# Value bias moved from VectorE to a mask-times-bias term added by GpSimd; weight casts moved from ScalarE to GpSimd

**Trace summary.** One profiled execution on the slowest core, in us unless ns is written; L12 is line 12 of the kernel. 1 busy time (PEld: TensorE's weight loads), 2 busy tenths in 40 slices (PEclk: granted clock), 3 DMA queues, 4 the chain that ended last, 5 costly groups with the idle time before them and its releaser, 6 DMA issues.

```text
span 758.3 us, 14800 instructions
## 1 busy us (share of the span) xinstructions
PE 679.2 (90%) x5653; PEld 408.5 (54%) x5653; DVE 553.6 (73%) x1170; ACT 447.2 (59%) x810; POOL 284.1 (37%) x234
## 2 busy tenths in 40 slices
PE   3877877777878859999999999999999999999998
PEld 2643333323333325766766676666665565666665
DVE  5579889989899747544599469946963986748654
ACT  2117799899786858755765676576463524434332
POOL 3000135445330015544487438644741533122111
PEclk9999999999899988999999999999999999999999
DMA  4722343343321022001000100010000000000000
GB/s 143 223 62 61 105 122 116 94 129 108 102 63 45 21 108 67 1 2 50 1 1 2 49 1 1 1 50 1 1 1 1 1 1 29 1 29 1 29 1 29
DMA packets 38926, 35.12 MB, mean 46 GB/s; under 512 B 6180, under 2 KB 34376, under 8 KB 38728
## 3 DMA queue, kind: packets, MB, share of 16 engines
q1 hardware_dynamic: 38856, 34.17, 14.9%
HBM read 25.49 MB, written 8.68 MB: 45 GB/s over the span
## 4 chain that ended last, share of the span: by engine, by line
PE 57%; DVE 3%; ACT 1%; issue 1%; POOL 0%; DVEq 0%; ACTq 0%; POOLq 0%
PE ps_h L1182 17%; PE ps_o L1201 17%; PE ps_h L1233 6%; PE ps_o L1262 4%; PE ps_o L1291 3%; PE ps_turn L1233 2%; PE ps_turn L1276 2%; PE ps_side L1216 1%; PE ps_turn L1283 1%; PE ps_turn L1145 1%; PE ps_o L1197 1%; POOL rstd L1942 0%; DVE w L1721 0%; DVE w L1737 0%; PE ps_side L1158 0%
## 5 line engine op out<-in xcount | busy, mean ns | idle before, releaser
L685 DVE TENSOR_REDUCE neg_max<-scores 128x2 f32<-128x512 f32 x256 | 161.8, 681 | 24.3 <-PE scores L352 23.6
L1882 POOL TENSOR_TENSOR hidden<-act_h,hidden 128x512 f16<-128x512 f32 (+1 forms) x100 | 120.3, 1203 | 119.6 <-ACT hidden L1422 119.3
L562 ACT ACTIVATE probs<-scores_t 128x512 f32<-128x512 f32 x256 | 139.3, 601 | 36.5 <-PE scores_t L368 33.6
L1201 PE MATMUL ps_o<-w,hidden 128*128 128x256 f16 x1056 | 131.6, 273 | 0.0
L1182 PE MATMUL ps_h<-x_t,w 128*128 128x512 f16 x528 | 128.3, 379 | 0.0
L1615 DVE TENSOR_TENSOR act_h<-act_h,gates 128x512 f32<-128x512 f32 x88 | 71.5, 813 | 67.6 <-ACT act_h L1411 64.8
L1201 PEld LDWEIGHTS ps_o<-w,hidden 128*128 128x128 f16 x1056 | 103.2, 98 | 24.9
L1411 ACT ACTIVATE act_h<-ps_h,b 128x512 f32<-128x512 f32 x88 | 60.8, 691 | 85.7 <-PE ps_h L1182 85.0
L400 PE MATMUL sums<-probs,v_wide 128*32 128x256 f32 x1024 | 82.6, 409 | 9.5 <-ACT probs L562 9.3
L352 PE MATMUL scores<-stack 25*128 25x256 f16 x512 | 55.7, 298 | 32.0 <-DVE neg_max L685 26.4
L1888 POOL TENSOR_TENSOR hidden<-act_h,hidden 128x512 f16<-128x512 f32 x32 | 39.8, 1243 | 115.4 <-ACT hidden L1443 115.4
(11 more groups left out here) (211 smaller groups left out, 1108.1 us busy)
## 6 DMA issues: line engine op xcount, KB each, us to landing
parts_room<-part SPq DMA_DIRECT2D x48, 128.0 KB, 2.0
stack<-parts_room SPq DMA_DIRECT2D x64, 96.0 KB
stage<-in_L_ffn_routed_w_dram SPq DMA_DIRECT2D x8, 704.0 KB, 4.3
x<-in_x_dram SPq DMA_DIRECT2D x4, 512.0 KB, 8.2
context<-in_ctx_dram SPq DMA_DIRECT2D x4, 512.0 KB, 7.0
summary<-summary_room SPq DMA_DIRECT2D x1, 2048.0 KB, 7.5
out_dram<-x SPq DMA_DIRECT2D x8, 256.0 KB, 2.2
stage<-in_L_ffn_gate_w_dram SPq DMA_DIRECT2D x4, 256.0 KB, 3.2
```

The lines of the kernel that those rows point to most:

```text
L562: act.activation(probs[:, (4 * n + g) % 3, r], scores_t[:, (16 * n + u) % 3, :].rearrange("p (s t) -> p s t", s=ST), ACT.Exp, scale=HD ** ...
L685: dve.tensor_reduce(neg_max[:, n % 2, at:at + ST], scores[:, score_bank(n, u), :].rearrange("p (s t) -> p s t", s=ST), AX.X, ALU.max, nega ...
L1201: mm = pe.matmul(ps_o[:, q // 2, q % 2, :], hidden[0:rows, n % BUFS, a, q * P:(q + 1) * P], rhs, start=(i == 0 and k == 0 and q % 2 == 0), ...
L1882: pool.tensor_tensor(hidden[0:rows, n % BUFS, 1], act_h[0:rows, n % BUFS], hidden[0:rows, n % BUFS, 0], ALU.subtract).then_inc(s["h_low"], 1)
```

**Starting point.**

| | us |
|---|---|
| median of 3 runs (range) | 760.47 (759.42 to 764.4) |
| the profiled execution, time | 760.08 |
| the profiled execution, span | 758.3 |
| PE busy, whole span | 679.2 |
| VectorE busy, whole span | 553.6 |
| ScalarE busy, whole span | 447.2 |
| GpSimd busy, whole span | 284.1 |
| 140 to 180 us: PE, VectorE, ScalarE, GpSimd busy of 40.0 | 30.56, 37.08, 36.91, 18.61 |
| 220 to 260 us: PE, VectorE, ScalarE, GpSimd busy of 40.0 | 33.59, 36.71, 30.25, 2.26 |
| VectorE adds of the value bias, L711, from 60 to 330 us (15) | 6.2 |
| ScalarE casts of weights, L578 (32) | 24.1 |
| residual adds L730, first and last start | 79.4, 276.1 |

**Task.**

```python
q = jnp.einsum('oc,bct->bot', Wq, target) + bq[None, :, None]
k = jnp.einsum('oc,bcs->bos', Wk, source) + bk[None, :, None]
v = jnp.einsum('oc,bcs->bos', Wv, source) + bv[None, :, None]
...
dot = mask * dot - (1.0 - mask) * NEG
amap = jax.nn.softmax(dot, axis=-1) * mask
out = jnp.einsum('bhts,bhds->bhdt', amap, v)
...
x = x + _L0_xattn_ref(_layernorm(x, axis=-1), ctx_2048, mask_Bx1x2048_fk1, mask_Bx1x2048_fk1, ...)
```

**Patch.** The mask row of each batch is read into all partitions (mask_wide, two buffers), GpSimd multiplies it by the value bias (one number per partition) and adds it to x (x_bias); the residual add waits for that. ScalarE copies the values without bias. GpSimd scales, casts and subtracts each weight piece in one go, one step earlier than the subtraction was. The rest of the diff drops or declares names.

```diff
@@ -119,7 +117,8 @@
         bias_turned = sb("bias_turned", [1, 2, P])
         one = sb("one", [1, 1])
         b_qk = sb("b_qk", [P, 2])
-        bv_rows = sb("bv_rows", [P, P])
+        bv_col = sb("bv_col", [P, 1])
+        mask_wide = sb("mask_wide", [P, 2, D])
         mask_rows = sb("mask_rows", [NB, D])
         penalty = sb("penalty", [NB, D], F16)
         mask_cols = sb("mask_cols", [P, ST, NB])
@@ -255,7 +248,7 @@
             for i, name in enumerate(("L0_xattn_bq", "L0_xattn_bk")):
                 sp.dma_start(bias_rows[:, i, :], dram[name].rearrange("(o d) -> o d", o=1)).then_inc(s["bias_in"], 16)
             sp.dma_start(decay[:], dram["L1_xattn_decay"].partition_broadcast(P)).then_inc(s["decay_in"], 16)
-            sp.dma_start(bv_rows[:], dram["L0_xattn_bv"].partition_broadcast(P)).then_inc(s["bv_in"], 16)
+            sp.dma_start(bv_col[:], dram["L0_xattn_bv"].rearrange("(p o) -> p o", o=1)).then_inc(s["bv_in"], 16)
             x_chunk(1)
             context_chunk(1)
             sp.wait_ge(s["penalty"], 1)
@@ -309,6 +302,10 @@
                     context_chunk(3)
                     x_chunk(2)
                     x_chunk(3)
+                if on(k):
+                    if k >= 2:
+                        sp.wait_ge(s["x_bias"], k - 1)
+                    sp.dma_start(mask_wide[:, k % 2, :], dram["mask_Bx1x2048_fk1"].rearrange("b o t -> (b o) t")[k].partition_broadcast(P)).then_inc(s[f"mask_wide{k % 2}"], 16)
                 if k == -3:
                     for i, name in enumerate(("L1_xattn_b_in", "L1_xattn_b_out")):
                         sp.dma_start(biases[:, i, :], dram[name].rearrange("(o d) -> o d", o=1)).then_inc(s["proj_bias_in"], 16)
@@ -436,6 +433,10 @@
 
             def turn_sums(n):
                 pe.wait_ge(s["sums_evac"], n + 1)
+                if n == MIDDLE_STEP:
+                    pe.wait_ge(s["mean_t"], 2)
+                if n == SUMMARY_STEP:
+                    pe.wait_ge(s["summary"], 1)
                 if n < LAST:
                     pe.wait_ge(s["v_done"], n + 2)
                 else:
@@ -562,26 +563,25 @@
                 act.activation(probs[:, (4 * n + g) % 3, r], scores_t[:, (16 * n + u) % 3, :].rearrange("p (s t) -> p s t", s=ST),
                                ACT.Exp, scale=HD ** -0.5).then_inc(s["exp"], 1)
 
+            def value_out(n):
+                act.wait_ge(s["v_mm"], n + 1)
+                if n == 0:
+                    act.wait_ge(s["wide"], 2)
+                if n >= 2:
+                    act.wait_ge(s["av_done"], 4 * (n - 2) + 4)
+                k = n - 1
+                if k == MIDDLE_STEP:
+                    act.wait_ge(s["mean_t"], 2)
+                if k == SUMMARY_STEP:
+                    act.wait_ge(s["summary"], 1)
+                dst = v_wide[:, n % 2, :, 0:HEADS * 32].rearrange("p s (h c) -> p s h c", c=32)[:, :, :, 16:16 + HD]
+                act.activation(dst, shared[:, 0, :].rearrange("p (s h d) -> p s h d", s=ST, h=HEADS), ACT.Copy).then_inc(s["v_done"], 1)
+
             def sums_out(n):
                 act.wait_ge(s["av_done"], 4 * n + 4)
                 if n > 0:
                     act.wait_ge(s["turned"], n)
                 act.activation(out_sums[:].rearrange("p g t -> p (g t)"), all_sums, ACT.Copy).then_inc(s["sums_evac"], 1)
-
-            def weights_high(i, at):
-                cuts = weight_piece(dram, w, stage, i)[1]
-                if len(cuts) == 1:
-                    src, dst, scale = cuts[0]
-                    if at == 0:
-                        act.wait_ge(s["piece_scaled"], cuts_before(i) + 1)
-                    src, dst = piece_parts(src, dst[0])[at]
-                    cast = act.activation(dst, src, ACT.Copy)
-                    if at == PIECE_PARTS - 1:
-                        cast.then_inc(s["piece_high"], 1)
-                elif at < len(cuts):
-                    src, dst, scale = cuts[at]
-                    act.wait_ge(s["piece_scaled"], cuts_before(i) + at + 1)
-                    act.activation(dst[0], src, ACT.Copy).then_inc(s["piece_high"], 1)
 
             def late(k, j):
                 if k == -2 and j in (3, 4):
@@ -612,11 +612,8 @@
                         exponent(b, 2 * i + 1)
                     if j == 4 and on(k + 6):
                         normalise(k + 6)
-                    if j in PART_SLOTS:
-                        at = PART_SLOTS.index(j)
-                        i = k - 2
-                        if 0 <= i < PIECES:
-                            weights_high(i, at)
+                    if j == 5 and on(k + 1):
+                        value_out(k + 1)
                     late(k, j)
 
             steps(step)
@@ -695,22 +692,13 @@
                 dve.scalar_tensor_tensor(out=max_part[:, 1, :], in0=turned, scalar=1.0 / MAX_UNIT, in1=max_part[:, 0, :],
                                          op0=ALU.mult, op1=ALU.subtract).then_inc(s["max_cut"], 1)
 
-            def value_out(n):
-                dve.wait_ge(s["v_mm"], n + 1)
-                if n == 0:
-                    dve.wait_ge(s["bv_in"], 16)
-                    dve.wait_ge(s["wide"], 2)
-                if n >= 2:
-                    dve.wait_ge(s["av_done"], 4 * (n - 2) + 4)
-                k = n - 1
+            def mean_out(k):
                 if k == MIDDLE_STEP:
+                    dve.wait_ge(s["v_mm"], k + 2)
                     dve.tensor_copy(middle_t[:].rearrange("p c b -> p (c b)"), shared[:, 1, 0:C * NB]).then_inc(s["mean_t"], 1)
                 if k == SUMMARY_STEP:
+                    dve.wait_ge(s["v_mm"], k + 2)
                     dve.tensor_copy(summary[:], shared[0:NB, 1, :]).then_inc(s["summary"], 1)
-                dst = v_wide[:, n % 2, :, 0:HEADS * 32].rearrange("p s (h c) -> p s h c", c=32)[:, :, :, 16:16 + HD]
-                dve.tensor_tensor(dst, shared[:, 0, :].rearrange("p (s h d) -> p s h d", s=ST, h=HEADS),
-                                  bv_rows[:].rearrange("p (h d) -> p h d", h=HEADS).unsqueeze(1).broadcast_to([P, ST, HEADS, HD]),
-                                  ALU.add).then_inc(s["v_done"], 1)
 
             def norm(n):
                 dve.wait_ge(s["turned"], n + 1)
@@ -726,6 +714,7 @@
 
             def add_out(n):
                 dve.wait_ge(s["backed"], n + 1)
+                dve.wait_ge(s["x_bias"], n + 1)
                 x = t["x"][:, n, :]
                 dve.tensor_tensor(x, shared[:, 1, :], x, ALU.add).then_inc(s["x1"], 1)
 
@@ -783,7 +772,7 @@
                     if j == 3 and on(k + 4):
                         part_low(k + 4)
                     if j == 5 and on(k + 1):
-                        value_out(k + 1)
+                        mean_out(k)
                     late(k, j)
 
             steps(step)
@@ -813,24 +802,32 @@
             pool.memset(scale_of[:, 1:2], UP * EXPERTS / P).then_inc(s["scale_of"], 1)
             pool.wait_ge(s["scale_of"], 2)
 
-            def weights_scaled(i):
+            def weights_cut(i):
                 pool.wait_ge(s[f"piece_in{i % 2}"], 16 * moves_until(i))
-                for src, dst, scale in weight_piece(dram, w, stage, i)[1]:
+                for c, (src, dst, scale) in enumerate(weight_piece(dram, w, stage, i)[1]):
                     by = scale_of[0:src.shape[0], 0:1] if scale == UP else scale_of[0:src.shape[0], 1:2]
                     if len(src.shape) == 3:
                         by = by.unsqueeze(2)
                     pool.tensor_tensor(src, src, by.broadcast_to(list(src.shape)), ALU.mult).then_inc(s["piece_scaled"], 1)
-
-            def weights_low(i):
-                for c, (src, dst, scale) in enumerate(weight_piece(dram, w, stage, i)[1]):
+                    pool.wait_ge(s["piece_scaled"], cuts_before(i) + c + 1)
+                    pool.tensor_copy(dst[0], src).then_inc(s["piece_high"], 1)
                     pool.wait_ge(s["piece_high"], cuts_before(i) + c + 1)
                     pool.tensor_tensor(dst[1], src, dst[0], ALU.subtract).then_inc(s["piece_low"], 1)
 
+            def add_bias(n):
+                pool.wait_ge(s[f"mask_wide{n % 2}"], 16 * (n // 2 + 1))
+                pool.wait_ge(s["bv_in"], 16)
+                wide = mask_wide[:, n % 2, :]
+                pool.tensor_tensor(wide, wide, bv_col[:].broadcast_to([P, D]), ALU.mult).then_inc(s["mask_bias"], 1)
+                pool.wait_ge(s["mask_bias"], n + 1)
+                pool.wait_ge(s["xn"], n + 1)
+                pool.tensor_tensor(t["x"][:, n, :], t["x"][:, n, :], wide, ALU.add).then_inc(s["x_bias"], 1)
+
             def step(k):
+                if on(k):
+                    add_bias(k)
                 if 0 <= k - 1 < PIECES:
-                    weights_scaled(k - 1)
-                if 0 <= k - 2 < PIECES:
-                    weights_low(k - 2)
+                    weights_cut(k - 1)
 
             steps(step)
 
```

More of the change, by code:

```diff
@@ L37 @@
 PIECES = 10
-PIECE_PARTS = 4
-PART_SLOTS = (0, 1, 2, 5)
 SUMS_SLOT = 6
@@ L168, in front_phase @@
```

(2 more changed lines are left out.)

**Forecast.** The prediction took VectorE to pace the attention stage, about 13.8 us per batch. Loop costs of 55, 8 and 13 us, less 1, made 75; some 5 came back, giving 830 us, range 803 to 848.

**Outcome.** Slower: a run takes 14.7% more time than it did.

The kernel takes 871.72 us (871.18 to 878.57, 3 runs) after the change, against 760.47 before: 1.147 times as long, with a 95% interval of 1.143 to 1.152. It is slower by 111 us. The profiled execution has a span of 869.9 us against 758.3, 111.6 more.

A forecast was written before the change was run, and what follows sets the result against it.

The forecast's parts named there:

- The loop that it foresaw: Attention stage: residual add waits for x_bias, next cut stands behind the add; 19.9 us per batch, 6.1 more than now.
- the leg from cut to add: On VectorE, cut's end to residual add: x_bias about 10.1 us after the cut with large pieces, 7.3 without, not within 3.6.
- Batch 9: Front-phase batch whose seven small moves go ahead of the mask row; claimed to cost about 8 us.
- the leg from add to cut: On VectorE, residual add's start to the next cut's end: 10.2 us as before, less 0.4 for the removed bias work.
- short waits for TensorE: VectorE's short waits in the attention stage were to vanish behind the new wait, giving back some 5 us.
- the work taken off would be worth 6 us: Attention stage: 0.4 us per batch off VectorE, 24.1 in all off ScalarE; alone some 6 us gained.
- GpSimd has room for the conversions: GpSimd was claimed to have room for the weight conversions moved to it; no size given.
- The other side: VectorE's and PE's queued work absorbs the late add, leaving only 6 us saved: 754 us; faster 0.02, within 1% 0.02.

**Why the prediction was wrong.**

The prediction said slower, 830 us in a range of 803 to 848; the kernel took 871.72. The loop that it foresaw did form, but its sum fell 42 us short, mostly because it left out what the new wait does to TensorE's clock.

Each turn of the front phase is counted here in two legs on VectorE: from the end of its cut of the maxima (the two instructions that split the maxima of a batch into fp16 parts) to the start of the residual add, and from that add to the end of the next cut.

**The main cause of the outcome.** The residual add on VectorE waits for a bias term whose mask row SyncE issues last in its step, behind the moves of VectorE's own results for later batches: the parts of queries and keys, and the cut of the maxima. As these are made behind the add on VectorE, this is a loop through VectorE, SyncE, the DMA and GpSimd. VectorE waits 93.2 us in front of 14 adds for it. With the same row issued at the head of the step and nothing else changed, the kernel took 760.49 us, as long as the kernel before. Behind that, the long wait leaves TensorE idle and its clock falls, and the legs from add to cut take 21.8 us more in all.

**That a loop would form, and the leg from cut to add.** The prediction put the bias term 10.1 us behind the cut with a large weight piece, and 7.3 us without one. From cut to add were measured 10.96 us on average over batches 0 to 8 (from 9.2 to 12.3) and 7.7 us over batches 10 to 13. Batch 9 was to cost 8 us more and cost 8.1. The terms inside: the row was issued 5.2 us after the cut instead of 4.2. The prediction had read 3.7 us from the end of the cut to the issue of the piece off one turn of the kernel before, and that was the shortest of nine. Already the next turn there, whose cut ends at 145.98, has 5.4 us:

```profile
151.41 0.45 SPq L302 DMA_DIRECT2D stage<-in_L_ffn_routed_w_dram  x1
```

The mean of the nine is 4.7 us before and 4.6 us after the change, so this part of the miss stood in the trace of the kernel before. The wait from the row's issue to GpSimd's start (4.2 us against about 4.4) and GpSimd (1.5 against 1.6) were as estimated. Without a piece that wait was 3.1 us, not the 2.0 of another transfer of 128 KB. The prediction's terms give this leg about 82 us of growth (9 x 6.5 + 8.4 + 4 x 3.7); it grew by 94.3, 12 us of the miss.

**The step that failed: the leg from add to cut.** The prediction kept this stretch at the 10.2 us of the kernel before, took 0.4 us off it, and let another 5 us come back from short waits for TensorE. It grew instead: the first nine batches averaged 12.5 us, against 10.6 before, and all thirteen legs together 156.7 us against 134.9. Expected were some 10 us less, measured 21.8 more; that is 32 of the 42 us, and the last two batches, 4.2 us shorter where 1 was expected, took 3 back. In batches 1 to 7 of the kernel before, the leg was 10.2 to 10.4 us and the granted clock 1.00. After the change the clock in the first eight legs was 0.81 in one of 11.7 us, 0.71 to 0.77 in those of 12.0, 0.59 to 0.63 in those of 13.0 to 13.2; ahead of the first scores of one of the latter TensorE had stood idle 8.9 us. TensorE has no more matmuls to do in it (93 to 97 records against 97 to 105) and VectorE a little less, but VectorE now waits for scores: 2.2 us and then 1.4 us in the leg of 13.15.

Three observations put this growth down to the clock. With filler matmuls put into TensorE's idle time, the legs of batches 1 to 7 lost 8 of their 14.8 us of growth, and all thirteen 7 of 21.8. Three legs there kept the clock at 1.00 behind waits of VectorE of 6.3, 4.9 and 2.6 us, and took 10.18, 10.83 and 8.51 us, where the kernel before had 10.17, 10.43 and 8.65. And in the kernel with only the weight casts moved, where nothing waits ahead of the add, one leg with the clock at 0.85 took 11.53 us, where seven others at 1.00 took 10.18 or 10.19. So the clock, at its lower level of 1.2 GHz for part of each leg, is shown as the main cause of this growth; that it is all of it rests on the three legs. The Trainium skill describes this in "TensorE: Matmul & The Clock Gate", in the section on HAM oscillation: a kernel whose bursts of matmuls are separated by waits for data throttles again in each wait and starts each burst cold. This trace agrees, with 0.63 granted in the leg behind a wait, against 1.00 in the same leg before.

**That the work taken off would be worth 6 us.** The prediction gave the 0.4 us of the bias add on VectorE as a gain in each batch. It is none: with the row issued in time a step was 13.46 us long without the bias add on VectorE, and with only the casts moved 13.47 with it. Where the add was, VectorE now waits 0.23 us for TensorE's scores, which come right behind the value projection. VectorE was busy for nearly all of the step, but at this place TensorE set the pace. Taking the casts from ScalarE did shorten every second step, which took 14.07 us before: from the second add to the ninth it is 94.2 us with the row issued in time, against 96.7. But the last seven batches take 87.0 us against 85.2 there, and from the first add to the last it is 196.4 us against 196.7, the whole kernel 760.49 us (ratio 0.997). Why the late batches give it back was not tried.

**That GpSimd has room for the conversions.** Right: with the casts alone on GpSimd the kernel took 758.97 us.

**The other side**, that queued work of VectorE and TensorE would cover the late add (754 us), did not come about: behind a cut that ends at 122.68, VectorE works on until 126.05 and TensorE until 126.5, and then VectorE stands idle until the add at 134.31 and TensorE until 135.39.

**What to carry to other kernels.**

Before putting a wait in front of an instruction, follow what feeds it through every queue in program order, the DMA issuer's too. Here a transfer that needed nothing of the same step stood at the end of a list behind transfers that depended on VectorE, and the same instruction at the head of the list costs nothing; the Trainium skill has the rule in "DMA: Bandwidth & Descriptors", in its rules for kernel authors: issue the DMA early and wait on it late. In this case that was worth 111 us. When a loop is priced from rows of a kernel that hardly waits, the stretches after the new wait are to be priced with TensorE's clock lowered, by rows taken at that clock: here 12.0 us at 0.71 to 0.77 instead of 10.2 to 10.4 at 1.00. And a term of the loop is to be read off several turns: one turn gave 3.7 us where the mean of nine was 4.7.

**What the runs showed of the hardware.**

- The same 97 or so matmul records between add and cut took TensorE 7.22 us of busy time with the granted clock at 1.00 (in the kernel with filler matmuls) and 8.77 at 0.81; 93 records took 10.60 at 0.63. More work given to TensorE in its idle time made the kernel slightly faster (867.09 against 871.72 us).
- A mask row, one row of DRAM read into 128 partitions (128 KB written), needed 3.1 us from its issue to GpSimd's start in the batches without a weight piece, where 128 KB from SBUF to DRAM took 2.0 to land. A 704 KB piece issued just before or just after it added about 1 us alike. Why the row is slower was not tried.
- The cast of a 128x1408 piece on GpSimd takes 1.36 or 3.40 us, by the kind of piece; the slow ones are those of w1, where source and destination are read and written in another order than they lie in. Whether the order is the reason was not tried.
